# Moving rarely run sweeps to the end of each engine's program

## What was changed

The last group of 25 sweeps is no longer inside the nested condition. `sweeps_of_block` now ends its nesting with a branch: to a label `long_chain` where the block needs them, and else to `short_chain`, which stands next and does what `skipped` did. Both go on at `joined`. The code at the `long_chain` labels of all four blocks is emitted by the new function `long_chains`, which each engine calls as the last thing of its program; ahead of it stands a branch to the engine's very end. Sweeps, conditions, semaphores and their counts are the same.

```diff
--- before.py
+++ after.py
@@ -301,9 +287,22 @@
         def xc_block(i, m, lane):
             return xc[:, i, m, lane * GL:(lane + 1) * GL, :].rearrange("p g n -> p (g n)")
 
-        def sweeps_of_block(eng, m, sweep, done, more, finish=None):
-
-
+        def long_chains(eng, engine, name, starts, sweep, finish=None):
+
+            end = nc.cur_bb
+            eng.br(f"{name}_ends")
+            for m in range(NBK):
+                with nc.body(f"{name}_long_chain{m}", parent=starts[m], valid_engines=[engine]):
+                    for k in range(SWEEPS - MORE_SWEEPS[-1], SWEEPS):
+                        sweep(m, k)
+                    if finish:
+                        finish(m, SWEEPS - 1)
+                    eng.br(f"{name}_joined{m}")
+            nc.switch_bb(f"{name}_ends", parent=end)
+
+        def sweeps_of_block(eng, name, starts, m, sweep, done, more, finish=None):
 
             for k in range(FIRST_SWEEPS):
                 sweep(m, k)
@@ -317,9 +316,14 @@
                     eng.sem_inc(s, (SWEEPS - k) * steps)
 
             def further(group, k):
-                if group == len(MORE_SWEEPS):
-                    if finish:
-                        finish(m, k - 1)
+                if group == len(MORE_SWEEPS) - 1:
+                    starts.append(nc.cur_bb)
+                    eng.br_cond(more[m] > group, f"{name}_long_chain{m}", f"{name}_short_chain{m}")
+                    nc.switch_bb(f"{name}_short_chain{m}", parent=starts[m])
+                    skipped(k)
+                    eng.br(f"{name}_joined{m}")
+                    nc.switch_bb(f"{name}_joined{m}", parent=starts[m])
+                    eng.nop()
                     return
                 with eng.If(more[m] > group):
                     for i in range(MORE_SWEEPS[group]):
@@ -712,8 +716,9 @@
                 candidate(it, 1)
                 next_gate_input(m, k, 1)
 
+            starts = []
             for m in range(NBK):
-                sweeps_of_block(act, m, sweep, [(s_gate[lane], CAND) for lane in both_lanes], more)
+                sweeps_of_block(act, "act", starts, m, sweep, [(s_gate[lane], CAND) for lane in both_lanes], more)
 
 
             def norm_relu(i, tile, done):
@@ -749,6 +754,7 @@
                       (hidden, 1), (copy_agg, 2), (hidden, 2), (copy_agg, 3), (norm3, 0), (hidden, 3), (norm3, 1),
                       (turn_g, 0), (norm3, 2), (copy_y1, 0), (norm3, 3), (turn_g, 1), (copy_y1, 1), (turn_g, 2),
                       (turn_g, 3), (copy_y1, 2), (copy_y1, 3)])
+            long_chains(act, mybir.EngineType.Activation, "act", starts, sweep)
 
         @block.vector
         def _(dve):
@@ -994,8 +1000,9 @@
                 kept_out(m, k, 0)
                 kept_out(m, k, 1)
 
+            starts = []
             for m in range(NBK):
-                sweeps_of_block(dve, m, sweep, [(s_state[lane], M) for lane in both_lanes], more)
+                sweeps_of_block(dve, "dve", starts, m, sweep, [(s_state[lane], M) for lane in both_lanes], more)
             for lane in both_lanes:
                 keep_rows(NBK - 1, lane)
 
@@ -1068,6 +1075,7 @@
                       (x3h, 2), (norm_h3, 1), (finish_a, 0), (stats_h3, 3), (norm_h3, 2), (mean_var_h3, 3), (x3h, 3),
                       (finish_b, 0), (norm_h3, 3), (finish_a, 1), (finish_b, 1), (finish_a, 2), (finish_b, 2),
                       (finish_a, 3), (finish_b, 3)])
+            long_chains(dve, mybir.EngineType.DVE, "dve", starts, sweep)
 
         @block.tensor
         def _(pe):
@@ -1370,8 +1378,9 @@
                 far(m, k, 0)
                 next_gate_input(m, k, 0)
 
+            starts = []
             for m in range(NBK):
-                sweeps_of_block(pe, m, sweep, [(s_sum[lane], C_SUM) for lane in both_lanes] + [(s_xi[lane], 1) for lane in both_lanes],
+                sweeps_of_block(pe, "pe", starts, m, sweep, [(s_sum[lane], C_SUM) for lane in both_lanes] + [(s_xi[lane], 1) for lane in both_lanes],
                                 more, finish)
 
 
@@ -1439,6 +1448,7 @@
                       (aggregate, 3), (mlp_out, 1), (mlp_in, 3), (mlp_out, 2), (mlp_out, 3), (turn_n3, 0), (rel_root, 0),
                       (conv, 0), (turn_n3, 1), (rel_root, 1), (turn_n3, 2), (conv, 1), (turn_n3, 3), (rel_root, 2),
                       (rel_root, 3), (conv, 2), (conv, 3)])
+            long_chains(pe, mybir.EngineType.PE, "pe", starts, sweep, finish)
 
 
 # ---- launch: every eighth step of a core's chain on one of its own graphs
```

## The program it belongs to

```python
def _L1_gnn_ref(h_e, adj, ...):          # second layer
    ...
    def step(h, i):
        x = jnp.take(h_e, i, axis=1)
        row = jnp.take(norm_adjT, i, axis=1)
        x_par = jnp.einsum('bj,bjd->bd', row, h)
        iou = x @ W_ioux.T + b_ioux + x_par @ W_iouh.T + b_iouh
        r, z = jnp.split(iou, 2, axis=1)
        r, z = (jax.nn.sigmoid(r), jax.nn.sigmoid(z))
        hc = jnp.tanh(x @ W_coux.T + b_coux + x_par * r @ W_couh.T + b_couh)
        h_new = z * x_par + (1.0 - z) * hc
        h = jax.lax.dynamic_update_slice(h, h_new[:, None, :], (0, i, 0))
        return (h, None)
    h_out, _ = jax.lax.scan(step, h_e, jnp.arange(n))

h = jnp.maximum(_layernorm(x, axis=-1), 0.0)
x = x + _L0_gnn_ref(h, adj, ...)
h = jnp.maximum(_layernorm(x, axis=-1), 0.0)
x = x + _L1_gnn_ref(h, adj, ...)
h = jnp.maximum(_layernorm(x, axis=-1), 0.0)
x = x + _L2_gnn_ref(h, adj, ...)
h = jnp.maximum(_layernorm(x, axis=-1), 0.0)
x = x + _L3_gnn_ref(h, adj, ...)
```

## Baseline

| quantity | value |
|---|---|
| time, median of 3 runs | 333.11 us (332.93 to 333.46) |
| span of the profiled execution, slowest core (core 2) | 330.1 us |
| spans of the 8 cores | 321.4 to 330.1 us |
| busy TensorE matmul / weight load | 83% / 78% |
| busy VectorE / ScalarE / GpSimd | 65% / 63% / 28% |
| instructions of the profile | 7973 |
| instruction transfers, two queues | 25 packets, 0.41 MB; 42 packets, 0.34 MB |

### Its profile

The page is one execution under the profiler, slowest core; times in us unless marked ns, Lnnn a source line. Parts: engine busy times, 40 slices in busy tenths (PEclk is TensorE's granted clock), DMA queues, the critical chain, the costliest instruction groups (busy, mean ns, idle before and its releaser), DMA issues. The chain is left out here.

```text
span 330.1 us, 7973 instructions; the slowest of 8 cores (321.4 to 330.1 us)
## 1 busy us (share of the span) xinstructions
PE 273.9 (83%) x2065; PEld 256.7 (78%) x2065; DVE 215.3 (65%) x1046; ACT 208.8 (63%) x790; POOL 92.3 (28%) x210
## 2 busy tenths in 40 slices
PE   5069999999999999999999689929947948917955
PEld 4059998998899999999999589919947938917944
DVE  0159999999888998989998435614532523615384
ACT  1158998998899999999887355503621622412752
POOL 2125534446455453442423100000000000303261
PEclk9569999999999999999999779967995996976999
DMA  4469300212000000000000000000000000000002
GB/s 117 103 158 225 106 4 1 76 24 49 18 4 2 2 3 2 2 1 3 3 1 2 2 2 0 2 8 13 8 5 7 12 8 10 8 8 4 1 0 65
DMA packets 19443, 8.80 MB, mean 27 GB/s; under 512 B 4512, under 2 KB 19376, under 8 KB 19376
## 3 DMA queue, kind: packets, MB, share of 16 engines
q1 hardware_dynamic: 18000, 7.39, 9.2%
q10 hardware_dynamic: 1376, 0.66, 0.9%
HBM read 6.60 MB, written 1.05 MB: 23 GB/s over the span
## 5 line engine op out<-in xcount | busy, mean ns | idle before, releaser
L1085 PE MATMUL bank<-xa_s,w_t 128*128 128x128 f32 x384 | 68.3, 285 | 1.0 <-DVE pre_s L835 0.6
L1085 PEld LDWEIGHTS bank<-xa_s,w_t 128*128 128x128 f32 x384 | 57.1, 198 | 2.7 <-DVE pre_s L835 1.3
L477 POOL TENSOR_TENSOR zw_s<-z_s,w_s 128x128 f32<-128x128 f32 x64 | 29.2, 457 | 67.8 <-ACT z_s L571 67.6
L1085 PE MATMUL bank<-w_s,w_t 128*128 128x128 f32 x258 | 43.9, 293 | 0.0
L683 ACT ACTIVATE r<-bank 128x128 f32<-128x128 f32 x38 | 10.5, 277 | 44.7 <-PE bank L1085 44.7
L585 ACT ACTIVATE h_a<-x_res,rs_a 128x128 f32<-128x128 f32 x64 | 30.8, 483 | 9.5 <-DVE rs_a L802 9.5
L1085 PEld LDWEIGHTS bank<-w_s,w_t 128*128 128x128 f32 x258 | 33.7, 190 | 1.5 <-DVE w_s L849 0.2
L505 POOL TENSOR_TENSOR x_res<-x_res,h_own 128x256 f32<-128x256 f32 x4 | 3.1, 802 | 93.1 <-DMA h_own<-h_rows 93.1
L829 DVE SCALAR_TENSOR_TENSOR hn_s<-bank,bcol,r_s 128x128 f32<-128x128 f32 x64 | 22.3, 349 | 10.4 <-ACT r_s L562 5.9
L1120 PE MATMUL bank<-ident,score 128*128 128x128 f32 x64 | 17.9, 280 | 12.5 <-DVE junk L808 12.5
L787 DVE BATCH_NORM_STATS2 st_a<-x_res 128x6 f32<-128x128 f32 x64 | 18.4, 289 | 14.8 <-DMA x_res<-in_x_dram 14.8
(11 more groups left out here) (185 smaller groups left out, 786.3 us busy)
## 6 DMA issues: line engine op xcount, KB each, us to landing
x_res<-in_x_dram SPq DMA_DIRECT2D x15, 256.0 KB, 6.4
adj_s<-in_adj_dram SPq DMA_DIRECT2D x1, 512.0 KB, 15.9
adjn_scr<-low_s SPq DMA_DIRECT2D x1, 512.0 KB, 3.2
out_dram<-o_s SPq DMA_DIRECT2D x4, 128.0 KB, 1.8
h_own<-h_rows SPq DMA_DIRECT2D x24, 16.0 KB, 1.8
x_res<-in_x_dram SPq DMA_DIRECT2D x2, 128.0 KB, 7.9
w<-in_L_gnn_W_dram SPq DMA_DIRECT2D x2, 128.0 KB, 2.7
w_nat<-in_L_gnn_W_ih_dram ACTq DMA_DIRECT2D x1, 192.0 KB, 5.2
```

Of the source, the lines that this page charges most:

```text
L477: g_.tensor_tensor(zw_s[:, :], z_s[:, :], w_s[:, t % 2, :], ALU.mult).then_inc(zo_done, 1)
L1085: return mm(out_, l, r, start=start, stop=True, skip_group_check=True)
```

## A guess before measuring

It took the second layer to be bound by a chain from TensorE to ScalarE to VectorE and back: 333.1 - 24.7 (stops) - 3.5 (clock) + 2.5 (branches, far jump) = 307.4 us; predicted 307.5 us, range 301 to 318 us.

## On the chip

Run time went down by 8.3%.

The changed kernel takes 307.21 us, median of 4 runs (305.5 to 310.19), against 333.28 us (332.93 to 335.12, 4 runs) before: 26.1 us less. The ratio is 0.9175, 95% interval 0.911 to 0.9241.

What follows compares the result with a forecast made beforehand.

Steps and rivals of the forecast that it cites:

- two stops one behind the other: Second layer's block ends: TensorE's 3.01 us and VectorE's 2.9 us at the first are fetches beyond 25 unneeded sweeps, in sequence.
- The jump over three sweeps: Block ends: at most three sweeps passed, target already loaded; if TensorE's misses in two blocks, 6 us return, 313 us.
- the forecast way to a slower kernel of 336 us: Any taken jump costs a 3 us fetch, so nothing is saved and the end jump adds 3 us; slower 0.04.
- Size of the stops: Four block ends: 8.7 + 8.7 us at the three inner ones, 4.5 + 2.8 at the last, 24.7 us off.
- the new branches: At the block ends: the branches themselves add 1.5 us.
- The clock: At each block end: shorter idle time keeps TensorE's clock up, 1 us for each end, 3.5 us off in all.
- The new far jump at the end: End of each engine's program: a new far jump, mostly beside the last store, adds 1 us.

## Looking back

### Why the prediction was right

**Cause.** The prediction said that each block ended in two stops one behind the other, TensorE's and then VectorE's, because each engine's jump over 25 unneeded sweeps leads to instructions that are not loaded. This held. With TensorE's sweeps alone moved to the end the kernel took 321.8 us, with ScalarE's and VectorE's alone 323.1 us, from about 332.5; each removed its own stop of about 3 us at each of four ends and left the other. With the new branch but the 25 sweeps still between it and its target the kernel took 333.7 us, so the distance of the target is what counts. That the stops go with transfers of instructions is seen in the two queues that carry these. Here are their packets on core 6 within the second layer, of the kernel before and then of the changed one (packets, MB, share of the DMA engines' time):

```profile
q8 instruction: 11, 0.18, 0.8%
q14 instruction: 20, 0.16, 0.5%
```

```profile
q8 instruction: 7, 0.11, 0.6%
q14 instruction: 7, 0.06, 0.3%
```

With TensorE's sweeps alone moved it was 8 and 20 packets, with ScalarE's and VectorE's alone 12 and 7, and with the new branch but all sweeps in place 11 and 20: the first queue follows TensorE's code, the second that of the other two. The main cause of the 26.1 us is these eight stops: the four block ends of core 6 shrank from 33.0 to 8.0 us in sum.

**The jump over three sweeps.** With the 25 sweeps moved, a block that stops early still jumps over up to three unneeded ones. This jump was taken to find its target loaded, with 313 us as the time if it did not in two blocks. It does: the changed kernel has no matmul of TensorE idle by issue on any core. How near this was is shown by six unused sweeps put between branch and target: TensorE alone had its stops back, 11.1 to 13.0 us on the eight cores, and the kernel took 324.0 us. The jumps are that short only because the group of 25 is the only long one.

That any taken jump costs 3 us however short, the forecast way to a slower kernel of 336 us, is out for the same reason. The Trainium skill, "Runtime: NRT & Kernel Launch", section "Instruction fetch mechanics", says that instructions are prefetched in sequence and that a taken branch to a target outside the two pages at hand makes the engine wait for a transfer. By that rule near jumps are free and far ones cost a transfer, and the runs agree: TensorE has no stop where one to three sweeps are passed, 3.0 us at the end of block 0 of core 2 where 26 are, and 3.1 us on core 6 where, with six unused sweeps added, eight are. How many bytes are near was not measured. The blocks of 16 KiB that the same section of the Trainium skill states fit the first instruction queue of the kernel before, TensorE's (0.41 MB / 25 = 16 KB), and not the second (0.34 MB / 42 = 8 KB).

**Size of the stops.** The eight stops of core 2 were added up to 24.7 us that would go, less 1.5 us for the new branches. The four ends of core 2 lost 34.23 - 7.92 = 26.3 us, but not by the stops alone. By the timelines the stops gave 23.3 us, as short waits stay in their place: 0.27 us ahead of TensorE's last candidate pair, and 0.02 to 0.32 us behind VectorE's last product. No cost of the branches beyond these is to be seen. The other 3.0 us are faster matmuls within the ends. At the end of block 0 a candidate pair took 0.46 us instead of 0.77 and four matmuls 0.71 instead of 1.23, at a granted clock of 1.00 instead of 0.50.

**The clock.** Less idle time was to keep TensorE's clock up, and 3.5 us were estimated for it. This term was too small by more than half: the three first sweeps behind the stops alone gave 4.7 to 4.8 us, and with the 3.0 us within the ends of core 2 it is 7.7 us there. The windows of these sweeps, core 6, of the kernel before and then of the changed one (span in us, its length, busy time of each engine, the granted clock, DMA share and GB/s), show it:

```profile
core 6: us, PE busy (x) PEld busy (x) DVE busy (x) ACT busy (x) POOL busy (x), PEclk, DMA share, GB/s
216.63:222.40 5.77, 5.77 (x36) 5.77 (x35) 2.73 (x10) 2.48 (x10) 0.00 (x0) 0.65 0.06 13
248.42:253.68 5.26, 5.26 (x36) 5.26 (x35) 2.67 (x11) 2.36 (x10) 0.00 (x0) 0.72 0.06 13
275.76:280.62 4.86, 4.84 (x30) 4.68 (x29) 2.65 (x10) 1.90 (x8) 0.00 (x0) 0.70 0.05 10
```

```profile
212.61:216.42 3.81, 3.81 (x36) 3.81 (x35) 2.49 (x11) 2.28 (x10) 0.00 (x0) 1.00 0.05 13
236.17:240.01 3.84, 3.84 (x36) 3.84 (x35) 2.46 (x11) 2.34 (x10) 0.00 (x0) 1.00 0.07 17
255.71:259.14 3.43, 3.42 (x30) 3.25 (x29) 2.48 (x11) 1.84 (x8) 0.00 (x0) 1.00 0.04 10
```

The same 36, 36 and 30 matmuls fill both, TensorE is busy throughout, and only the clock differs: partly at 1.2 GHz after stops of over 3 us, at 2.4 GHz all through after waits of at most 1 us. With only one of the two stops removed, TensorE still stood for over 3 us, and these first sweeps of core 6 summed to 14.8 and 15.1 us instead of 15.9: the clock came back in full only with both.

**The new far jump at the end.** Each engine now jumps over the moved sweeps to end its program. 1 us was estimated for this, and the term was too small. VectorE ended its program 2.5 us behind its last addition instead of at once, which lengthened the span by 0.6 to 0.9 us on cores 6 and 2. Beyond the span, a run of the changed kernel takes 3.2 to 4.1 us, where it was about 2 us (1.72 to 3.17 in the 21 runs of the kernel before that were made beside the experiments); that is some 1.9 us more. With the 25 sweeps left out altogether, 301.9 us were measured with 2.0 us beyond the span. The jump is not the whole story of these 1.9 us: the kernel with six unused sweeps has the same jump at its end and only 2.0 us beyond the span. What makes them stays open.

**Why the total fits so closely.** 307.4 was the sum and 307.2 was measured, closer than its terms, and this closeness is luck. The ends and the clock together gave 4.3 us more than forecast on core 2 and 3.1 us more on core 6 (31.0 and 29.8 against 26.7 us, the branches taken off), and the end of the program took back some 1.5 to 2 us more. The rest is the scatter ahead of the layer, which happened to favour core 2 (2.7 us earlier) and to burden core 6 (2.6 us later), the slowest afterwards.

### What to carry to other kernels

Code that is skipped is not free: where all engines of a chain jump over a long unrolled body, each pays, here, a stop of about 3 us, one behind the other if one's jump comes before and the next one's after the value that is handed over. Put rare bodies behind the rest of the program, and keep what common paths jump over short in each engine's own instructions; a "short" body for VectorE can be a long one for TensorE. Look for it as TensorE idle by "issue", and as waits for another engine's sequencer just behind a branch, and add the slow clock behind each stop to its price. What a block pays that does need the 25 sweeps, now with two far jumps, was not measured: no block of the eight cores needed more than six sweeps.

### What was not expected of the hardware

- Moving code to the end of a program costs time at the end: VectorE's drain comes 2.5 us behind its last instruction, and in two of the three kernels with TensorE's sweeps at the end 3.2 to 4.5 us beyond the span instead of 2.0.
- The stops vary: with only TensorE's sweeps moved, core 6 waited up to 4.7 us for VectorE's semaphore steps, and its third block end took 6.92 us where its second took 4.89. What lengthens a single fetch was not tried.
- Code that runs straight on can stop too: ScalarE stood 2.38 us for issue ahead of an `xc` copy, just ahead of the layer, on cores 0, 3, 4 and 7 before and on 3, 5, 6 and 7 after, and nowhere on the others. Core 6 has this stop only with the change, so it may be most of the 2.6 us by which its layer starts later; what brings it about was not tried.
